# Self-attention loop of a decoder layer: VectorE copies the turned head ahead of its pass over the new scores

**Profiler page.** One profiled execution on the slowest core, in us unless ns is written; L12 is line 12 of the kernel. 1 busy time (PEld: TensorE's weight loads), 2 busy tenths in 40 slices (PEclk: granted clock), 3 DMA queues, 4 the chain that ended last, 5 costly groups with the idle time before them and its releaser, 6 DMA issues.

```text
span 241.3 us, 6288 instructions; the slowest of 8 cores (236.5 to 241.3 us)
## 1 busy us (share of the span) xinstructions
PE 219.8 (91%) x2502; PEld 168.6 (70%) x2504; DVE 158.4 (66%) x309; ACT 127.3 (53%) x253; POOL 77.6 (32%) x93
## 2 busy tenths in 40 slices
PE   7999785999988899999889999999999999999980
PEld 7588573788867768877677777686776775877750
DVE  3375452677768986632748948869977487646755
ACT  2237444998778875641436455636445433134871
POOL 6053414522473450442036725142881000000000
PEclk9999799999999999999999999999999999999997
DMA  6989997898999871410000000040499900003001
GB/s 177 239 312 145 198 203 251 216 202 260 180 267 311 240 213 44 128 49 0 0 3 3 3 3 3 3 174 4 129 137 160 186 8 3 0 1 109 3 0 43
DMA packets 17350, 27.78 MB, mean 115 GB/s; under 512 B 1733, under 2 KB 12746, under 8 KB 17066
## 3 DMA queue, kind: packets, MB, share of 16 engines
q1 hardware_dynamic: 15402, 23.72, 36.7%
q0 software_dynamic: 1488, 2.88, 7.9%
q10 hardware_dynamic: 432, 0.79, 1.3%
HBM read 22.14 MB, written 6.56 MB: 119 GB/s over the span
## 4 chain that ended last, share of the span: by engine, by line
PE 66%; DMA 14%; DVE 8%; issue 5%; ACT 5%; SPq 1%; POOL 0%; DVEq 0%; ACTq 0%; POOLq 0%
PE ps L901 12%; PE ps L882 11%; DMA scratch_r<-r_sb 6%; PE ps L708 5%; PE ps L685 5%; PE ps L743 4%; DMA scratch_q<-q_hl 4%; PE ps L930 3%; PE ps L846 3%; DMA qst<-scratch_q 3%; PE ps L914 3%; PE ps L757 2%; DMA bias<-scratch_r 2%; PE ps L984 2%; PE ps L613 2%
## 5 line engine op out<-in xcount | busy, mean ns | idle before, releaser
L1235 ACT ACTIVATE probs<-ps 128x1024 f32<-128x1024 f32 x32 | 31.1, 1023 | 25.0 <-PE ps L882 25.0
L1490 DVE TENSOR_SCALAR probs<-probs 128x1024 f32<-128x1024 f32 x32 | 25.1, 796 | 16.0 <-ACT probs L1235 16.0
L540 POOL TENSOR_TENSOR key<-rot_a,rot_b 128x256 f32<-128x256 f32 x16 | 14.3, 891 | 58.9 <-DVE rot_b L1360 58.7
L901 PE MATMUL ps<-probs,val 128*32 128x256 f32 x512 | 30.9, 382 | 0.5 <-DVE probs L1490 0.5
L555 POOL TENSOR_TENSOR k_l<-key,k_h 128x512 fp32r<-128x512 f32 x16 | 21.9, 1368 | 19.5 <-ACT k_h L1117 19.5
L1377 DVE CUSTOM_DVE_ANT_0 sc<-ps,bias 128x512 f32<-128x512 f32 x32 | 21.7, 683 | 8.3 <-DMA bias<-scratch_r 6.6
L882 PE MATMUL ps<-q,k_h 32*128 32x256 f32 x512 | 25.1, 290 | 0.8 <-ACT q L1202 0.7
L1140 ACT ACTIVATE probs<-sc,neg_max 128x512 f32<-128x512 f32 x32 | 23.3, 728 | 3.0 <-PE ps L743 2.6
L882 PEld LDWEIGHTS ps<-q,k_h 32*128 32x128 f32 x512 | 18.9, 185 | 6.5 <-issue 5.3
L901 PEld LDWEIGHTS ps<-probs,val 128*32 128x32 f32 x512 | 15.0, 109 | 11.2 <-DVE probs L1490 1.0
L1496 DVE TENSOR_TENSOR pairs<-probs 128x1024 f32<-128x1024 f32 x16 | 21.8, 1364 | 0.6
(11 more groups left out here) (188 smaller groups left out, 465.7 us busy)
## 6 DMA issues: line engine op xcount, KB each, us to landing
scratch_r<-r_sb SPq DMA_DIRECT2D x12, 384.0 KB, 4.8
bias<-scratch_r SPq DMA_DIRECT2D x8, 384.0 KB, 4.7
bias<-scratch_r SPq DMA_DIRECT2D x8, 256.0 KB, 4.5
kst<-k_hl SPq DMA_DIRECT2D x12, 128.0 KB, 6.5
moe_up<-in_upT POOLq DMA_DIRECT2D x4, 352.0 KB, 9.7
ctx_in<-in_ctx SPq DMA_DIRECT2D x4, 256.0 KB, 8.3
stage<-in_xWkv SPq DMA_DIRECT2D x2, 512.0 KB, 9.4
trig<-in_trig SPq DMA_DIRECT2D x4, 256.0 KB, 6.9
```

The source lines that it names most:

```text
L901: mm = pe.matmul(ps[h * XR:(h + 1) * XR, XO_BANK, part * NQ:(part + 1) * NQ], val[:, 2 * j + kk_, o:o + XR], probs_2[:, (2 * d + h // 2) % ...
L1235: act.activation(probs_2[:, b % PROBS], ps[:, 2 * a:2 * a + 2, :], ACT.Exp, scale=XD ** -0.5).then_inc(exp2_done, 1)
L1490: dve.tensor_scalar(probs_2[:, b % PROBS], probs_2[:, b % PROBS], CLIP_HI, CLIP_LO, ALU.min, ALU.max).then_inc(clip_done, 1)
```

**Starting point.**

- time, median of 3: 242.47 us
- the profiled execution: its time, its span: 243.1 us, 241.3 us (core 2, the slowest; cores 236.5 to 241.3)
- PE busy: 219.8 us (91%)
- DVE busy: 158.4 us (66%)
- ACT busy: 127.3 us (53%)
- score pass, L1377: x32, mean 683 ns
- copy of the turned head by VectorE, L1385: x21, mean 687 ns
- four transposes of a head, L743: x128, mean 276 ns of one
- chain that ended last: PE 66%, DMA 14%, DVE 8%, issue 5%, ACT 5%

**Computes.**

```python
scores = jnp.einsum('bhid,bhjd->bhij', Q, K) / jnp.sqrt(jnp.asarray(d, q.dtype))
rel_emb = rel_table[rel_idx]
scores = scores + jnp.einsum('bhid,ijd->bhij', Q, rel_emb)
attn = jax.nn.softmax(scores, axis=-1)
ctx = jnp.einsum('bhij,bhjd->bhid', attn, V)
```

**Modification.** In VectorE's loop the guarded call `turned(n - 4)` moves from behind the score pass (and behind a reciprocal that stands in steps 18 and 33) to the head of the step.

```diff
         for n in range(SELF_STEPS):
+            if 0 <= n - 4 < N and not by_scalar(n - 4):
+                turned(n - 4)
             if n < N:
                 biased(n)
             if n in (H + 2, N + 1):
@@
                 dve.reciprocal(rden[:, qt * H:(qt + 1) * H], den[:, qt * H:(qt + 1) * H]).then_inc(rden_done, 1)
-            if 0 <= n - 4 < N and not by_scalar(n - 4):
-                turned(n - 4)
             if n - 1 in DEN_STEPS:
```

**Effect.** Run time went up by 1.1%.

With the change the kernel takes 246.76 us, the median of 6 executions (246.07 to 257.97), beside 245.19 us of the kernel before (242.4 to 257.68). Both medians hold executions in which one die was disturbed; the ratio leaves these out, as do the ratios, times and spans given further down: 1.0108, with a 95% interval of 1.0055 to 1.0161. So the change costs between 1.3 and 3.9 us of 242.47.

The account below looks back on a forecast made before the run. TensorE was taken to set the pace over the self loop, so VectorE's order could return only TensorE's waits on it. The sum was 242.47 - 1.0 + 0.6 = 242.1 us, between 240.6 and 243.9 us.

Parts of the forecast that it names:

- gain of 1.0 us: Self loop: time on the path returned from TensorE's 1.7 us of waits for VectorE's copies, before new waits, about 1.0 us.
- One term: Stretch from 82 us: TensorE stands 0.66 us for the copy at 83.25; moving it ahead gives about 0.6 us.
- The other term: Near 74 us: TensorE stands 0.61 us; its transposes end only near 74.4, so about 0.35 us comes back.
- third wait: TensorE's 0.46 us wait for a copy that itself waited for TensorE; the order does not touch it.
- reserve of 0.6 us for new waits: Later score pass, often behind a waiting copy, frees the bank later for scores two heads on; 0.6 us allowed.
- path that the forecast did name: TensorE's scores two heads on find their bank free later, as the score pass starts after the copy; 0.6 us left.
- way to slower: After VectorE's 21 copies TensorE stands 0.13 us each for the score pass, 2.7 us, 245.2 us; slower over 1%: 0.10.

**Why the prediction was wrong.**

The forecast was 242.1 us, no change beyond 1%, between 240.6 and 243.9 us; the kernel became 1.1% slower (ratio 1.0108, 1.0055 to 1.0161), with no execution below 246.07 us.

**The main cause.** VectorE's copy of a turned head waits for TensorE's transposes nearly every time (18 of 21 times, 14.8 us, on one core after the change; 13 of 21 times before), while the score pass that it was put in front of was mostly ready earlier (before the change it waited on that core four times for its scores and once for a bias, of 32). So the swap does not move a ready copy ahead of a slow pass, it holds a ready pass behind a copy that has to wait. On one core the copy waited 1.18 us, the pass started at 45.62 us, the exponential on ScalarE stood 0.77 us for the pass's row minimum, the cast and ScalarE's own copy of another turned head followed in its queue, and TensorE stood 0.71 us for that copy ahead of its next transposes. Summed over the loop, ScalarE's wait for the minimum grew from 0.4 to 0.7 us per core to 8.1 to 10.8 us. The time from TensorE's transposes of one head to those of the next grew by 0.71, 0.40, 0.30, 0.25, 0.37 and 0.15 us behind the heads 1, 3, 7, 11, 15 and 23, all of them copied by ScalarE: 2.18 us together, in a loop that is 1.98 us longer. Behind head 15 TensorE stood for another copy in the same queue, that of a relative term, and 0.10 us behind head 23 is the second path, named at the end of this paragraph. With the swap in only the 8 steps that feed such a copy these six gaps were as long as with the swap everywhere (12.88 and 12.86 us in all, 10.68 before); with the swap kept everywhere but the exponential taken one step later they went back to 10.62 us (10.49 with the later exponential and no swap) and the kernel was at 1.0019 (0.9986 to 1.0051) of the one before. That the delay passes through ScalarE's queue is thereby shown for all of the 2.18 us but about 0.1. With the later exponential the swap still lengthens the loop by 0.93 us (59.02 against 58.09), by a second path: TensorE itself waits for the score pass before it writes the next scores.

**What stood right.** TensorE sets the pace in the loop, and the order of VectorE's work matters only where TensorE waits on it. Nor did the kernel get faster by 1%.

**The gain of 1.0 us was over-sized.** The forecast held that TensorE would get back 1.0 us of its waits for VectorE's copies. One term was 0.6 us for a copy that started at 83.25 us behind a score pass that began at 82.64. After the change the stretch looks like this (timeline of core 5):

```profile
78.45 0.68 DVE L1385 COPY probs_t<-ps 128x512 f32<-128x512 f32 x1
...
79.06 0.67 DVE L1377 CUSTOM_DVE_ANT_0 sc<-ps,bias 128x512 f32<-128x512 f32 x1
...
79.66 0.68 DVE L1359 TENSOR_TENSOR rot_a<-ps,trig 128x512 f32<-128x512 f32 x1
...
80.27 0.67 DVE L1360 TENSOR_TENSOR rot_b<-ps,trig 128x512 f32<-128x512 f32 x1
...
80.86 0.68 DVE L1385 COPY probs_t<-ps 128x512 f32<-128x512 f32 x1
...
81.68 0.63 PE L743 MATMUL ps<-ident,probs 128*128 128x128 f32 x4 [0.56 <-DVE probs_t L1385]
```

Between the two copies stand a score pass and two rotations, 2.41 us from 78.45 to 80.86. Before, the same three stood between them in another order, on core 2 ahead of the score pass at 82.64 and the copy at 83.25, 2.40 us from copy to copy:

```profile
80.85 0.68 DVE L1385 COPY probs_t<-ps 128x512 f32<-128x512 f32 x1
81.45 0.68 DVE L1359 TENSOR_TENSOR rot_a<-ps,trig 128x512 f32<-128x512 f32 x1
...
82.05 0.68 DVE L1360 TENSOR_TENSOR rot_b<-ps,trig 128x512 f32<-128x512 f32 x1
```

VectorE is full in both stretches (3.80 of 3.80 us from 80.2 before, 3.20 of 3.20 us from 78.4 after), and in a full queue a swap of neighbours repeated in every step leaves the distance from copy to copy as it was. The forecast said so itself and then counted the 0.6 us all the same; TensorE still stands 0.56 us in place of 0.66. What came back in this stretch is 0.12 us behind head 18 and 0.17 us behind head 17, the latter a median of cores that differed by up to 0.7 us before. The other term was 0.35 us for TensorE's stand of 0.61 us near 74 us, ahead of the transposes of head 15. It was read on the slowest core, where the pass had come late by its bias: the gap there was 1.62 us, and the median of the eight cores was 1.47 us both before and after. After the change six cores still stand 0.46 or 0.47 us at this place, behind the copy that itself waits for TensorE. On the core that was read 0.15 us could be had at most, on most of the others nothing. The third wait stayed as forecast (0.43 us by subtraction of the figures shown, 0.46 us in the trace, and 0.46 us after on most cores). So 0.29 us came back, not 1.0.

**The reserve of 0.6 us for new waits was sized for the wrong path.** It asked who needs the score pass next and took TensorE's next scores. The pass's other reader, the exponential, was not followed, and what stands behind it in ScalarE's queue neither. Here lies the step that failed: the reserve held nothing for that path, and it cost about 2 us. The path that the forecast did name is real but small. In the kernel as changed 8 to 12 of 30 score loads on each core start within 0.08 us of the end of the pass's row minimum (0.30 us at the least before), which lengthened the loop by 0.15 us behind head 20, by 0.10 us behind head 23 and by 0.05 us or less elsewhere. Once the exponential came a step later, TensorE stood 0.9 us in four waits for the score pass. The forecast's way to slower, TensorE standing 0.13 us for the score pass after each of 21 copies, 2.7 us in all, had nearly the right size by the wrong road: had the time come out there, it would have been luck, as this wait holds a few tenths of a microsecond and the loop grew almost wholly in six gaps, by way of ScalarE.

The Trainium skill's page "PSUM — Partial Sum Buffer", section "Engine vs sequencer instructions", says that the queues of ScalarE, VectorE and GpSimd are strictly first in, first out. This case agrees: in the changed kernel the score pass did not overtake the copy that waited 1.18 us; it started at 45.62 us, 0.61 us behind the copy's start.

**What stays open.** The loop explains about 2.0 us of a loss between 1.3 and 3.9 us. In the profiled executions the rest of the kernel, from the last transposes to the end, is as long as before (134.58 and 134.56 us, medians of the cores); the loop starts 0.52 us later, behind code that the change doesn't touch. The time of the slowest core follows the loop only roughly: with the swap and ScalarE's copy put ahead of its exponential the median loop was 2.5 us longer than before, about 1.0%, yet the ratio was 1.0033 (0.9979 to 1.0087). In the profiled executions TensorE's waits for copied relative terms sum to 10.3 us over the eight cores before and 14.5 us after (from 40 to 112 us), and the slowest core after, core 3, had the longest loop, 63.42 us. These copies stand behind the exponential too, and the scratch transfers wait for them, so the change may lengthen that path; but the spread from core to core is as large in other kernels (one core at 63.20 us with the later exponential alone, which was not slower), and no run isolates it.

**What to carry to other kernels.**

Before moving an instruction ahead of its neighbour on an in-order engine, see which of the two is ready first: in this loop the copy, whose row shows an idle time and a releaser, belonged behind the pass that was ready, although the copy feeds the bottleneck. Then follow every reader of the instruction that is pushed back, through all that stands behind that reader in its own queue, until the bottleneck is met again. And where a queue is full, count the work between two successive instances of the operation that matters: if the new order leaves it the same, little is gained (here 0.10 us of a wait of 0.66 us). Read a gain on all cores before counting it, since a wait on the slowest one may be that core's own. And a list of waits leaves out the short ones: the distance from the end of the instruction that releases to the start of the one that waits shows them.

**What the runs showed that was not expected.**

Half of a reorder can be worse than none: with the swap in only the 12 steps that feed no copy of ScalarE the loop was 1.05 us longer (59.43 against 58.38), mostly since at four changes of order two score passes of 0.68 us fall in front of one copy. ScalarE showed the same sensitivity as VectorE: its waiting copy ahead of its exponential cost 2.28 us of loop with VectorE's order untouched. And the exponential had a whole step to spare: one step later it left the kernel at 0.9992 (0.9959 to 1.0025).
